# Softmax probabilities stored to scratch in the layout in which they are read back

### What is the reference?

```python
def L0(x, adj, Wq, Wk, Wv, Wo, bo, gamma, beta):
    Q, K, V = x @ Wq, x @ Wk, x @ Wv
    sc = einsum('bld,bmd->blm', Q, K) / sqrt(D)
    mask = adj == 0
    sc = where(mask, -inf, sc)
    sc = where(all(mask, axis=-1, keepdims=True), 0.0, sc)
    w = softmax(sc, axis=-1)
    out = einsum('blm,bmd->bld', w, V)
    return layer_norm(x + out @ Wo + bo, gamma, beta)

def L1(adj, hid, W, b, gamma, beta):
    parts = []
    for j in range(2):
        m = (adj == j + 1).astype(float32)
        parts.append(einsum('bnm,bmd->bnd', m / (sum(m, -1, keepdims=True) + 1e-13), hid))
    return layer_norm(relu(concatenate(parts, -1) @ W + b) + hid, gamma, beta)
```

### What does the change do?

The scratch tensor takes the layout in which the reader wants it: for each block column j and row r inside a block, the eight row blocks (a, t) and the pieces k, q lie in one run of 2 KB. The store becomes four, one for each group a of 32 partitions, each with runs of 512 bytes; the read-back becomes one transfer with one run of 2 KB for each partition. For folded graphs ScalarE writes the exponentials in pieces of 64 elements that lie 128 apart, and the semaphore counts and the view in VectorE's transpose follow.

```diff
-        prob_d = nc.dram_tensor("prob_scratch", [2, N, N], F32, kind="Internal").ap()
+        prob_d = nc.dram_tensor("prob_scratch", [2, P // Q, Q, P // Q, T * C * Q], F32, kind="Internal").ap()
...
+        def blocked(a):
+            return a.rearrange("p (j e) -> p j e", j=P // Q)
+
+        def prob_folds(t):
+            return blocked(prob[:, :, :].rearrange("p t m -> p (t m)"))[:, :, t * C * Q:(t + 1) * C * Q]
...
         def folds_count(p, c):
-            return 32 * p + 16 * (P // Q) * ((c - HEAD) // 2 + 1)
+            return 8 * p + 16 * ((c - HEAD) // 2 + 1)
+
+        def out_count(p, c):
+            return 64 * (p + c) - 64 * (HEAD - 1)
...
                 wait(sp, prob_set, T * (p + c) + T)
-                sp.dma_start(prob_d[c % 2].rearrange("(t p) m -> p t m", p=P), prob[:, :, :]).then_inc(p_out, 16)
+                for a in range(P // Q):
+                    sp.dma_start(prob_d[c % 2].rearrange("j r a e -> a r j e")[a],
+                                 prob[a * Q:(a + 1) * Q, :, :].rearrange("r t m -> r (t m)")
+                                 .rearrange("r (j e) -> r j e", j=P // Q)).then_inc(p_out, 16)
...
-                wait(sp, p_out, 16 * (p + c) - 16 * (HEAD - 1))
-                for j in range(P // Q):
-                    sp.dma_start(prob_blocks[j * Q:(j + 1) * Q, c % 2, :, :, :],
-                                 prob_d[c % 2].rearrange("(i r) (j k q) -> j r i k q", r=Q, k=C, q=Q)[j])\
-                      .then_inc(p_in[c % 2], 16)
+                wait(sp, p_out, out_count(p, c))
+                sp.dma_start(prob_blocks[:, c % 2, :, :, :].rearrange("p i k q -> p (i k q)"),
+                             prob_d[c % 2].rearrange("j r a e -> (j r) (a e)")).then_inc(p_in[c % 2], 16)
...
                 if folded(c - 1):
-                    wait(act, p_out, 16 * (p + c) - 16 * HEAD)
+                    wait(act, p_out, out_count(p, c - 1))
...
-                    act.activation(prob[:, t, :], neg_score[:, t, :], ACT.Exp, scale=-1.0,
+                    act.activation(*((prob_folds(t), blocked(neg_score[:, t, :])) if folded(c) else
+                                     (prob[:, t, :], neg_score[:, t, :])), ACT.Exp, scale=-1.0,
...
-                dve.transpose(BQ[:, :].rearrange("p (k i r) -> p k i r", k=C, r=Q),
-                              prob_blocks[:, c % 2, :, :, :].rearrange("p i k q -> p k i q"))\
+                dve.transpose(BQ[:, :].rearrange("p (k t a r) -> p k a t r", k=C, t=T, r=Q),
+                              prob_blocks[:, c % 2, :, :, :].rearrange("p (a t) k q -> p k a t q", t=T))\
```

### What did one profiled run look like?

One profiled execution on the slowest core, in us unless ns is written; L12 is line 12 of the kernel. 1 busy time (PEld: TensorE's weight loads), 2 busy tenths in 40 slices (PEclk: granted clock), 3 DMA queues, 4 the chain that ended last, 5 costly groups with the idle time before them and its releaser, 6 DMA issues.

```text
span 360.0 us, 10078 instructions
## 1 busy us (share of the span) xinstructions
PE 347.6 (97%) x2626; PEld 331.9 (92%) x2626; DVE 333.5 (93%) x1101; ACT 330.3 (92%) x840; POOL 307.3 (85%) x387
## 2 busy tenths in 40 slices
PE   7999999999999999999999999999999999999991
PEld 6998999999999999999999999999999999999780
DVE  2888789999999999999999999999999999989886
ACT  3678889999999999999999999999999999989963
POOL 0266588999999999999999999999999989989974
PEclk9999999999999999999999999999999999999996
DMA  7848366687667666775766677576667768653203
GB/s 207 231 117 175 91 170 169 151 195 187 183 169 189 174 173 172 175 188 161 192 174 178 157 187 189 156 192 179 182 161 182 172 167 181 182 152 89 61 12 105
DMA packets 134983, 58.75 MB, mean 163 GB/s; under 512 B 101168, under 2 KB 134960, under 8 KB 134960
## 3 DMA queue, kind: packets, MB, share of 16 engines
q1 hardware_dynamic: 133312, 57.31, 62.9%
q10 hardware_dynamic: 1648, 1.18, 1.0%
HBM read 34.60 MB, written 15.47 MB: 139 GB/s over the span
## 4 chain that ended last, share of the span: by engine, by line
PE 70%; ACT 7%; POOL 5%; DVE 5%; issue 4%; DMA 4%; SPq 3%; DVEq 0%; ACTq 0%; POOLq 0%
PE bank L386 15%; PE bank L382 15%; PE bank L383 15%; PE bank L439 12%; PE bank L459 3%; PE bank L463 3%; PE bank L458 3%; DMA prob_blocks<-prob_scratch 3%; ACT square L676 2%; SPq L259 1%; ACT prob L707 1%; ACT y L663 1%; DMA wk_s<-in_L_gnn_Wk_dram 1%; SPq L274 1%; ACT maskT L686 1%
## 5 line engine op out<-in xcount | busy, mean ns | idle before, releaser
L663 ACT ACTIVATE y<-y,affine 128x256 f32<-128x256 f32 x122 | 66.3, 594 | 4.3 <-POOL affine L1282 4.3
L383 PE MATMUL bank<-w_hi,nb_hi 128*128 128x256 f32 x248 | 64.3, 282 | 0.0
L382 PE MATMUL bank<-w_lo,nb_hi 128*128 128x256 f32 x248 | 64.1, 281 | 0.0
L676 ACT ACTIVATE square<-y,ln_sum 128x256 f32<-128x256 f32 x122 | 61.3, 504 | 2.4 <-DVE y L964 0.9
L1319 POOL TENSOR_TENSOR x_bo<-x_s,bo_r 128x512 f32<-128x512 f32 x32 | 41.5, 1297 | 13.5 <-DMA bo_r<-in_L_gnn_bo_dram 10.3
L923 DVE TENSOR_SCALAR_CACHE_REDUCE mask_n<-adj_s 128x256 bf16<-128x256 int32 x128 | 51.0, 406 | 0.3
L386 PE MATMUL bank<-w_hi,nb_lo 128*128 128x256 f32 x248 | 49.8, 282 | 0.6 <-DVE nb_lo L909 0.6
L1276 POOL TENSOR_TENSOR rstd<-var_eps,minus_half 128x2 f32<-128x2 f32 x64 | 44.5, 696 | 5.0
L383 PEld LDWEIGHTS bank<-w_hi,nb_hi 128*128 128x128 f32 x248 | 46.7, 188 | 0.0
L382 PEld LDWEIGHTS bank<-w_lo,nb_hi 128*128 128x128 f32 x248 | 46.7, 188 | 0.1
L1306 POOL TENSOR_TENSOR h_lo<-h,h_hi 128x512 fp32r<-128x512 f32 x31 | 40.2, 1298 | 6.3 <-ACT h_hi L735 6.1
(11 more groups left out here) (160 smaller groups left out, 1234.4 us busy)
## 6 DMA issues: line engine op xcount, KB each, us to landing
adj_s<-in_adj_dram SPq DMA_DIRECT2D x32, 256.0 KB, 3.0
x_s<-in_x_dram SPq DMA_DIRECT2D x32, 256.0 KB, 2.9
x_blocks<-in_x_dram SPq DMA_DIRECT2D x126, 64.0 KB, 2.4
out_dram<-y SPq DMA_DIRECT2D x31, 256.0 KB, 2.2
prob_scratch<-prob SPq DMA_DIRECT2D x27, 256.0 KB, 2.2
prob_blocks<-prob_scratch SPq DMA_DIRECT2D x108, 64.0 KB, 2.2
mask_t<-mask_n SPq DMA_TRANSPOSE x64, 3.0
w_s<-in_L_gnn_W_dram SPq DMA_DIRECT2D x1, 512.0 KB, 5.1
```

The lines of the kernel that those rows point to most:

```text
L382: pe.matmul(dst, a_hi, b_lo, start=(n == 0), stop=False)
L383: pe.matmul(dst, a_hi, b_hi, start=False, stop=False)
L663: act.activation(y, y, ACT.Identity, bias=affine[:, g % 2, layer, 0, t:t + 1], scale=affine[:, g % 2, layer, 1, t:t + 1]).then_inc(norm_se ...
L676: act.activation(square[:, T * layer + t, :], ends(layer, g)[t][:, 0:D] if g >= late(layer) else y[:, t, :], ACT.Square, scale=-float(D), ...
```

### How long did it take before?

| | before |
|---|---|
| median of 3 runs | 363.49 us (361.31 to 364.30) |
| the profiled execution's own time | 361.85 us |
| its span | 360.0 us |
| PE (TensorE) busy | 347.6 us, 97% |
| DVE (VectorE) busy | 333.5 us, 93% |
| ACT (ScalarE) busy | 330.3 us, 92% |
| POOL (GpSimd) busy | 307.3 us, 85% |
| DMA packets | 134,983; 101,168 of them under 512 B |
| bytes moved | 58.75 MB, mean 163 GB/s |
| queue of SyncE's transfers (q1) | 133,312 packets, 62.9% of 16 engines' span |

### Faster or slower?

The edit cost 2.3% of the run time.

| | before | after |
|---|---|---|
| median of 6 runs each | 363.21 us (361.31 to 364.61) | 371.0 us (368.88 to 372.25) |
| ratio to before | | 1.0226, 95% interval 1.0194 to 1.0257 |
| the profiled execution's span | 360.0 us | 370.5 us |
| PE busy | 347.6 us | 353.9 us |
| VectorE's transpose waiting for the read-back | 3 times, 2.3 us | 17 times, 11.5 us |

The account below looks back on a forecast made before the run. TensorE was taken to set the loop's pace, the probability round trip binding only in 3 of 27 transposes (2.3 us). From the 363.49 us median about 1 us came off: 362.4 us, range 358.5 to 368.0.

Parts of the forecast that it names:

- SyncE's issues are neutral: SyncE's queue: four stores and one read-back replace one and four, about 0.45 us each; the last read-back issue stays about put.
- A margin of a few tenths: Step with VectorE's transpose at 192.58: block back at 192.2 (landing 2.2 us) or 192.9 (2.9), a few tenths either way.
- Fewer packets, so it lands near 2.2 to 2.6 us: Per step 1664 fewer packets, about 45,000 of 134,983; read-back behind x blocks lands at 2.2 to 2.6 us, not 3.84.
- About 1 us gained from the late steps: VectorE's transpose waits: most of 2.3 us freed, about 1 us off the median, half the gain given back by tighter steps.
- The strongest way to slower: Read-back at 2.9 us or later; 27 folded steps x 0.3 is 8 us, giving 371; slower by over 1%: 0.26.

### Why was the prediction wrong: the single read-back lands later?

**The main cause.** The one 256-KB read-back lands 3.1 us after its issue, where each of the four 64-KB parts had landed in 2.2. It is issued no earlier than the last of those parts was, so the probabilities are back about 0.9 us later, and the kernel takes 371.0 us instead of 363.2 (1.0226). With the same read-back issued 1.5 us earlier, and all else as changed, it takes 0.9985 of the kernel before. The table sets the runs side by side; "complete" is the offset of the last read-back issue from the step's first store issue plus the median landing.

| kernel | last issue, us | landing, us | complete, us | waits of the transpose (times, us in all) | ratio to before |
|---|---|---|---|---|---|
| after, read-back ahead of the block loads | 3.16 | 3.1 | 6.3 | 0 | 0.9985 |
| after, a quarter read (64 KB) | 4.64 | 2.1 | 6.7 | 3, 1.7 us | 0.9990 |
| before | 4.62 | 2.2 | 6.8 | 3, 2.3 us | 1 |
| after, half read (128 KB) | 4.64 | 2.3 | 6.9 | 3, 2.0 us | 1.0016 |
| after (256 KB) | 4.64 | 3.1 | 7.7 | 17, 11.5 us | 1.0226 |
| after, read-back in four parts | 5.87 | 2.0 | 7.9 | 22, 16.7 us | 1.0397 |
| before, store in four parts | 5.92 | 2.1 | 8.0 | 26, 23.9 us | 1.0528 |

Up to about 6.9 us the time stands still: TensorE has 70% of the chain of work that ended last in the kernel before, 80% with the early read-back, 70% and 68% with the quarter and the half (30% in the changed kernel). From 7.7 us on the time is higher, and rises with each later arrival. No run lies between 6.9 and 7.7. In the kernel before, the transpose began alternately 7.2 and 7.8 us behind the store and waited in 3 steps of 27, so data that come at 7.7 us are late in every other step, which fits the 17 waits of the changed kernel.

**"SyncE's issues are neutral": right.** The forecast was that three more store issues and three fewer read-back issues leave the last read-back issue where it was. It was 4.62 us behind the store and is 4.64 us. With the store split alone, in the old layout, nothing makes up for the three more issues: the last read-back issue came 5.92 us behind the store, and the kernel took 380.37 us against 360.74.

**"A margin of a few tenths": right.** The forecast put the completion at 192.2 or 192.9 in a step whose transpose began at 192.58, depending on whether the transfer would land as a 64-KB one or as a 256-KB one. By the same step the data were complete about 0.4 us ahead of need before, and would be 0.5 us behind it at the landing measured after.

**"Fewer packets, so it lands near 2.2 to 2.6 us": this step failed.** It had two faults. The count was wrong: I read the old read-back as 2048 packets of 128 B, while k and q lie side by side and make 1024 runs of 256 B, so a step loses 640 packets and not 1664 (134,983 - 117,703 = 17,280 = 27 x 640). And the inference was wrong: with 13% fewer packets but the same 58.75 MB the queue's time on the engines rose, from 226.4 to 239.0 us. The issue row of x_s, another 256-KB load, said 2.9 us in the very rows that were quoted, and it was the one to take. With all bytes and the 2-KB runs, but in four transfers, each landed in 2.0 us; with half of the bytes in one transfer the landing was 2.3, with all of them 3.1. It is the size of the single transfer that counts here, and its direction: the 256-KB stores of the probabilities in the kernel before landed in 2.2 us, while 256-KB loads took 2.7 to 3.2 us in every run.

The Trainium skill's "DMA: Bandwidth & Descriptors", section "Anatomy of one DMA", puts a transfer at about 2.0 us plus its bytes over 436 GB/s, for the GpSimd path; an estimate from that page is 2.15 us for 64 KB and 2.6 us for 256 KB. For these transfers, which SyncE issues, the read-back's landing is near that at 64 KB (2.0 to 2.2 us) and not at 256 KB, which took 3.1 us among the other traffic, so the measurement decides. The Trainium skill's "DMA: Bandwidth & Descriptors", section "Rules for kernel authors", advises one 128-partition transfer over two on separate halves of the partitions, since both would run on the same 16 engines. The run with the read-back in four parts comes out the same way, at 1.0397 against 1.0226 for the single one; its trace shows another reason, that a part's earlier landing (2.0 us against 3.1) is more than lost by its later issue (5.87 us behind the first store issue against 4.64).

**"About 1 us gained from the late steps": it did not come.** The 2.3 us of waits became 11.5. The gain could only exist if the read-back landed sooner.

**"The strongest way to slower": this is what happened.** It was told as a read-back landing at 2.9 us or later, the transpose 0.5 us late in every folded step, 27 x 0.3 us = 8 us, 371 us; measured are 3.1 us and 371.0 us. A slower outcome was given a chance of about a quarter. That the number fits so well is in part luck, as no row gave the 0.3: the transpose waited not in every step but in 17 of 27, for 0.68 us each on average, 11.5 us in all, and the stretch from the first to the last transpose grew by 7.75 us, which is 0.29 us a step.

What was missed is that the wait feeds back on itself. The transpose stands ahead of the next graph's scores in VectorE's order, and the next store hangs on those, about 2.9 us behind the transpose in both kernels. So a late transpose makes the next store late, and with it the next read-back. In a step near 190 us the transpose began 7.76 us behind the store, against 7.21 in such a step before, and the next store 2.86 us later, 10.62 us in all. That is no floor for every step: steps whose read-back landed in 2.8 us lasted 10.3 to 10.4 us, and some whose read-back took 3.6 to 3.7 us lasted 11.1. The mean over 19 steps was 10.65 us, against 10.41 before.

**What stays open.** The head of the profiled execution after, up to the first folded step, was 2.0 us longer than before (first store at 51.21 and 49.21 us). In the six runs of altered kernels, whose heads do the same work but for two memsets in two of them, the first transpose of a folded graph came at 56.7 to 58.4 us, around the 57.99 of before and not the 60.23 of after, so this is taken as scatter and not explained. Whether the new layout costs a fraction of a microsecond per step that an early read-back hides was to be tested by moving the read-backs of the kernel before ahead of the block loads; that kernel took 368.7 us (1.0227) for another reason, SyncE's own wait of 41.7 us for the store, and the question stays open. With the early read-back the changed kernel took 0.9985 of the kernel before, whose transpose waited 2.3 us in all; an estimate of the most that can be hidden is thus about 2 us. Why a larger load lands later at all, and by more from 128 to 256 KB (0.8 us) than from 64 to 128 KB (0.2 us), was not tried either.

### What carries over to other kernels?

Time a round trip through DRAM to the last byte: offset of the last issue plus the landing of a transfer of that size, taken from a row of the same size and the same direction in the same kernel, and set it against the moment of need. Parts that are issued one after the other overlap their bytes with the issues; merged into one, the bytes start to move only at the issue, so merging saves issue slots but must be issued earlier by what its landing grows. Here moving the merged read-back ahead of four loads with slack took the kernel from 1.0226 to 0.9985 of the kernel before, while the same move with an unsplit store took it to 1.0227.

### What did the runs show of the hardware?

- Fewer packets did not mean less engine time: 17,280 fewer of 134,983 with the same bytes, and the queue was busy for 239.0 us instead of 226.4. With the read-back in four transfers of the same 2-KB runs it was 60.5% x 372.2 = 225.2 us, and with the single one issued early 64.7% x 358.3 = 231.8. So the higher figures go with the single 256-KB transfer, but they scatter, and most of the extra time is not in its own packets. Counted by packet size in the traces, its 3,456 packets of 2 KB took 29.0 us (26.4 when issued early, 26.7 in four transfers), while the 65,024 packets of 256 B that other transfers make took 83.6 us (77.7 and 75.2).
- What the read-back's longer runs saved, the store's shorter runs took back. With the new layout and four read-backs, the read-back's packets of 2 KB took 26.7 us where its packets of 256 B had taken 106.5 - 75.2 = 31.3. The store's packets of 512 B took 27.2 us where its packets of 1 KB had taken 111.2 - 88.2 = 23.0.
- A 64-KB read-back lands in 2.0 to 2.2 us whether it is 256 runs of 256 B (before), 128 of 512 B (the quarter) or 32 of 2 KB (the four parts).
- Direction counts beside size. These are 256-KB rows of the kernel before, a store and then two loads (KB, us to landing):

```profile
prob_scratch<-prob SPq DMA_DIRECT2D x27, 256.0 KB, 2.2
```

```profile
adj_s<-in_adj_dram SPq DMA_DIRECT2D x32, 256.0 KB, 3.0
x_s<-in_x_dram SPq DMA_DIRECT2D x32, 256.0 KB, 2.9
```

- SyncE's queue stood still behind a single 256-KB store when the read-back was next in line: 2.5 us to landing, 41.7 us of waits in all. With 64-KB parts, which landed in 1.8 us each and the first of them during the later issues, it was 19.1 us.
